# Cross attention of a perceiver block: the maxima run two blocks ahead and the work between head pairs is interleaved

## The diff under test

The last context block finds its own maxima of pair 0, between its value products. Context blocks 1 and 2 also find the maxima of pair 1 for blocks 0 and 1, from row buffers of their own. In attention the maxima run two blocks ahead, and the last two blocks of a pair work on the pair after the next. The first two key blocks are loaded within the context stage, and its stores are waited for only after the first loads of the attention stage were issued. Weight chunks are loaded one at a time at three places of a pair. The maxima are reduced and negated (now on ScalarE) ahead of a pair's last two blocks, and the last block issues the first scores of the next pair. Outputs and sums are copied in the first two blocks of the next pair; the reciprocals of pairs 0 to 2 are taken in halves in blocks 0 to 5 of pair 3, and that of pair 3 straight from the accumulators.

```diff
...
+        def earlier_units(b):
+
+            return TT * b + (2 * TT if not isinstance(b, int) or b >= 3 else TT if b == 2 else 0)
+
+        def late_pair(i, u):
+
+            b = 2 * i + u
+            if isinstance(b, int) and b in (1, 2):
+                return b - 1, 1
+            return (b, 0) if isinstance(b, int) and b == CTX_BLOCKS - 1 else None
...
+                    load_km(u, u, 0)
+                    if is_first(i):
+                        load_km(2 + u, u, 1)
...
+                    if not before_end(i, u, 1):
+                        for n in range(2):
+                            sp.wait_ge(stored[n], STORES * (HALF_BLOCKS - 1))
+                            k.load_k(sp, 0, n, n)
...
                 for u in range(2):
-                    sp.wait_ge(stored[u], STORES * HALF_BLOCKS)
-                    sp.wait_ge(km_in[u], 16 * len(KM_ROWS) * HALF_BLOCKS)
+                    sp.wait_ge(km_in[u], KM_IN * HALF_BLOCKS)
+                    sp.wait_ge(km_in[2 + u], KM_IN)
...
+                    def late_unit(j):
+                        if late:
+                            n, pair = late
+                            slot, loads = (2 + n, 1) if pair else (n % 2, HALF_BLOCKS)
+                            unit_max(earlier_units(b) + TT + j, pair, slot, j, loads if j == 0 else None)
...
                     values(i, u, 2)
+                    late_unit(2)
...
                     if more:
                         transposes(*nxt, 3)
                     values(i, u, 3)
+                    late_unit(3)
...
-                last = CTX_BLOCKS - 1
-                for j in range(TT):
-                    unit_max(TT + TT * last + j, 1, j, HALF_BLOCKS if j == 0 else None)
...
+        def max_block(p, b):
+
+            if isinstance(b, int) and b >= TURN:
+                return p + 2, b - TURN
+            return p + 1, b + 2
...
-                def load_weights(p):
-
+                def load_m(q, x, n):
+                    sp.dma_start(km[n][:], k.heads(q, max_memory(x))[:, 0]).then_inc(m_loaded[n], 16)
+
+                def load_weights(p, n):
+
+                    if not 1 <= p < PAIRS:
+                        return
                     if p > 1:
-                        sp.wait_ge(w_lo, PIECES * (p - 1))
-                    for n in range(STAGES):
-                        c = STAGES * (p - 1) + n
-                        w = ((k.xwo, k.wk[0], k.wq_l[0], k.wv[0], k.wo[0])[c] if c < 5
-                             else k.wf1[0, :, (c - 5) * D:(c - 4) * D])
-                        sp.dma_start(k.stage[:, n], w.rearrange("(c p) n -> p c n", p=P)).then_inc(w_staged, 16)
+                        sp.wait_ge(w_lo, PIECES * (p - 2) + CH * (n + 1))
+                    c = STAGES * (p - 1) + n
+                    w = ((k.xwo, k.wk[0], k.wq_l[0], k.wv[0], k.wo[0])[c] if c < 5
+                         else k.wf1[0, :, (c - 5) * D:(c - 4) * D])
+                    sp.dma_start(k.stage[:, n], w.rearrange("(c p) n -> p c n", p=P)).then_inc(w_staged, 16)
...
-                    load_m(1, b, (KB + b) % 2)
+                    load_v(0, b, b)
                 for b in range(2):
-                    load_k(0, b, b)
-                    load_v(0, b, b)
-                load_weights(1)
+                    load_m(1, b + 2, b)
+                for u in range(2):
+                    sp.wait_ge(k.stored[u], k.stores)
                 assert KB % 2 and PAIRS == 4
                 for p in range(PAIRS):
-                    with sp.Fori(0, (KB - 3) // 2) as i:
+                    for b in range(2):
+                        block_done(p, b, (p * KB + b) % 2)
+                    load_weights(p, 2)
+                    with sp.Fori(1, (KB - 5) // 2) as i:
                         for u in range(2):
                             block_done(p, 2 * i + u, (p * KB + u) % 2)
-                    for b in range(KB - 3, KB):
+                    load_weights(p + 1, 0)
+                    for b in range(KB - 5, KB):
                         block_done(p, b, (p * KB + b) % 2)
-                    if 1 <= p < PAIRS - 1:
-                        load_weights(p + 1)
+                        if b == KB - 3:
+                            load_weights(p + 1, 1)
...
+                def out_scale(p, half, total, raw):
+
+                    part = slice(half * TOK // 2, (half + 1) * TOK // 2)
+                    v.reciprocal(o_inv[:, part], total[:, part]).then_inc(out_inv, 1)
+                    dve.wait_ge(out_inv, 2 * p + half + 1)
+                    if p and not half:
+                        dve.wait_ge(oh_done, p)
+                        dve.wait_ge(ol_done, p)
+                    v.tensor_tensor(o_t[:, part], raw[:, part], o_inv[:, part], ALU.mult).then_inc(out_scaled, 1)
 
...
-                    with dve.Fori(0, KB - PIECES + 1 if p else KB) as b:
-                        block_work(b, False)
+                    if p == PAIRS - 1:
+                        for b in range(KB):
+                            if b == FIRST_PIECE + 1:
+                                dve.wait_ge(w_staged, 16 * STAGES * p)
+                            block_work(p, b, b > FIRST_PIECE)
+                            if b < 2 * p:
+                                n, half = b // 2, b % 2
+                                dve.wait_ge(pv_copied, n + 1)
+                                dve.wait_ge(sums_copied, n + 1)
+                                if n and not half:
+                                    out_low(n - 1)
+                                out_scale(n, half, o_sum[:, n, :], o_raw[:, n, :])
+                            if b == 2 * p:
+                                out_low(p - 1)
+                        weight_low(p, KB)
+                        continue
+                    with dve.Fori(0, FIRST_PIECE + 1 if p else TURN) as b:
+                        block_work(p, b, False)
                     if p:
...
-                        out_low(p - 2)
+                        with dve.Fori(FIRST_PIECE + 1, TURN) as b:
+                            block_work(p, b, True)
+                    pair_max(p + 1)
+                    for b in range(TURN, KB):
+                        block_work(p, b, p > 0)
                     if p:
-                        out_scale(p - 1)
...
+                def negate_maxima(p):
+
+                    act.wait_ge(rmax_done, p + 1)
+                    if p:
+                        act.wait_ge(rows_ready, p)
+                    a.activation(rneg[:], rmax[:], ACT.Copy, scale=-1.0 / M_UNIT).then_inc(rneg_done, 1)
+
...
+                def out_copy(p):
+                    act.wait_ge(pv_done, P_BUFS + (p + 1) * STEPS)
+                    a.activation(o_raw[:, p, :], pv[:], ACT.Copy).then_inc(pv_copied, 1)
+
+                def sums_copy(p):
+                    act.wait_ge(sums_ready, p + 1)
+                    a.activation(o_sum[:, p, :], side[:], ACT.Copy).then_inc(sums_copied, 1)
+
...
-                        exponentials(b)
+                            exponential(p, b, j)
+                            if p and b == 0 and j == 0:
+                                out_copy(p - 1)
+                            if p and b == 1 and j == 1:
+                                sums_copy(p - 1)
...
+                    for b in range(TURN, KB):
+                        for j in range(SUB):
+                            exponential(p, b, j)
+                            if j == 1:
+                                negate_maxima(p + 1) if b == TURN else row_maxima(p + 1)
+                        if p:
+                            weight_high(p, b)
...
-                def block_steps(p, i, u, last):
+                def block_steps(p, b, i=0):
+                    last = isinstance(i, int) and b == KB - 1
                     for j in range(0, SUB, 2):
                         for n in range(2):
                             if j + 2 < SUB:
-                                scores(p, i, u, j + 2 + n)
+                                scores(p, b, i, j + 2 + n)
                             elif not last:
-                                scores(p, i, u + 1, n) if u == 0 else scores(p, i + 1, 0, n)
-                        if p + 1 < PAIRS:
-                            tile_max(p + 1, i, u, j)
+                                scores(p, b + 1, i, n)
+                            elif p + 1 < PAIRS:
+                                if n == 0:
+                                    pe.wait_ge(rows_done, 2 * (p + 2))
+                                scores(p + 1, 0, 0, n)
+                        if isinstance(i, int) and b == 0 and j == 0:
+                            if p:
+                                pe.wait_ge(pv_copied, p)
+                            t_.matmul(pv[:], zero[:], k.q_hi[:, 0, :], start=True, stop=False)
+                        tile_max(p, b, i, j)
                         for n in range(2):
-                            weigh(p, i, u, j + n, last and j + n == SUB - 1)
```

(76 more changed lines are left out.)

271 lines of the change are left out of this document (133 added, 138 removed).

## What the kernel has to compute

```python
def _L0_xattn_ref(x, latents, gamma_x, beta_x, gamma_l, beta_l, Wq, Wkv, Wo):
    # x: context (1, 8192, 512); latents (1, 512, 512); 8 heads of 64
    xn = layer_norm(x, gamma_x, beta_x)
    ln = layer_norm(latents, gamma_l, beta_l)
    q = (ln @ Wq).reshape(b, m, h, d)
    ...
    k_x = rope_rotate_k(k_x)                      # keys of the context are rotated
    k = jnp.concatenate([k_x, k_l], axis=2)       # 8192 context + 512 latent tokens
    v = jnp.concatenate([v_x, v_l], axis=2)
    sim = jnp.einsum('bhid,bhjd->bhij', q, k)
    attn = jax.nn.softmax(sim, axis=-1)
    out = jnp.einsum('bhij,bhjd->bhid', attn, v)
    return out.transpose(...).reshape(b, m, INNER) @ Wo
...
x = x + _L0_xattn_ref(ctx_1024, _layernorm(x), ...)
x = x + _L0_attn_ref(_layernorm(x), ...)          # 8 layers of linear attention and feed-forward
x = x + _L0_ffn_ref(_layernorm(x), ...)           # 16 experts picked by token
```

## The kernel as it stood

| Figure | Before |
|---|---|
| median of three runs | 2335.05 us |
| time of the profiled execution | 2334.41 us |
| its span | 2332.6 us |
| TensorE busy | 2170.2 us (93%) |
| VectorE busy | 1659.8 us (71%) |
| ScalarE busy | 1099.6 us (47%) |
| GpSimd busy | 973.3 us (42%) |
| granted TensorE clock, mean | 0.976 |

### Its profile

One profiled execution on the slowest core, in us unless ns is written; L12 is line 12 of the kernel. 1 busy time (PEld: TensorE's weight loads), 2 busy tenths in 40 slices (PEclk: granted clock), 3 DMA queues, 4 the chain that ended last, 5 costly groups with the idle time before them and its releaser, 6 DMA issues. The chain is left out here.

```text
span 2332.6 us, 38439 instructions
## 1 busy us (share of the span) xinstructions
PE 2170.2 (93%) x12735; PEld 1094.4 (47%) x12735; DVE 1659.8 (71%) x2398; ACT 1099.6 (47%) x1718; POOL 973.3 (42%) x651
## 2 busy tenths in 40 slices
PE   6899999979999899899699999999999999999858
PEld 2344444423223233233365565757565575757433
DVE  6677777569979989869575766666575756667672
ACT  4122232234445445455364655656464655656343
POOL 0243444459889799788220402222220302222140
PEclk9999999989999999999899999999999999999979
DMA  3345444242222323322323333332333333342230
GB/s 115 134 141 176 144 155 168 98 154 88 88 72 90 115 88 93 119 84 79 112 78 111 84 125 100 127 118 91 111 98 109 100 127 100 117 128 73 94 109 19
DMA packets 159719, 252.63 MB, mean 108 GB/s; under 512 B 11382, under 2 KB 63862, under 8 KB 159606
## 3 DMA queue, kind: packets, MB, share of 16 engines
q1 hardware_dynamic: 159606, 250.96, 33.5%
HBM read 212.00 MB, written 36.70 MB: 107 GB/s over the span
## 5 line engine op out<-in xcount | busy, mean ns | idle before, releaser
L817 POOL TENSOR_TENSOR h_lo<-h_lo,probs 128x896 f32<-128x896 f32 (+1 forms) x272 | 543.9, 1999 | 58.2 <-ACT probs L929 38.1
L63 PE MATMUL l_mm<-l_xt_hi,wt_hi 128*128 128x256 f16 (+3 forms) x1568 | 413.5, 275 | 19.7 <-ACT hf L1574 11.5
L1218 POOL TENSOR_TENSOR l_rstd<-l_var_eps,neg_half 128x1 f32<-128x1 f32 x68 | 65.6, 965 | 840.0 <-DVE l_var_eps L1270 840.0
L65 PE MATMUL l_mm<-l_xt_hi,wt_lo 128*128 128x256 f16 (+3 forms) x1568 | 412.8, 275 | 1.2 <-issue 1.2
L64 PE MATMUL l_mm<-l_xt_lo,wt_hi 128*128 128x256 bf16 (+3 forms) x1568 | 413.3, 275 | 0.0
L929 ACT ACTIVATE probs<-sc 128x1024 f32<-128x1024 f32 x272 | 274.3, 1023 | 291.6 <-PE sc L977 238.4
L874 DVE TENSOR_TENSOR h_lo<-h_lo,probs 128x128 f32<-128x128 f32 (+1 forms) x272 | 300.2, 1103 | 23.9 <-ACT probs L929 22.9
L832 DVE TENSOR_REDUCE pmax<-mx 128x1024 f32 x204 | 249.1, 1221 | 41.1 <-PE mx L964 32.9
L988 PE MATMUL pv<-probs,vb 128*64 128x512 f32 x1088 | 268.5, 615 | 0.0
L976 PE MATMUL sc<-q_hi,ka 128*128 128x512 f16 x544 | 211.5, 389 | 12.9 <-DMA kh<-keys 5.6
L65 PE MATMUL l_tok<-wt_hi,h_lo 128*128 128x512 f16 x576 | 218.3, 379 | 0.0
(11 more groups left out here) (268 smaller groups left out, 3667.8 us busy)
## 6 DMA issues: line engine op xcount, KB each, us to landing
stage<-in_L_attn_Wf SPq DMA_DIRECT2D x64, 1024.0 KB, 5.2
keys<-wt_hi SPq DMA_DIRECT2D x136, 128.0 KB
ka<-keys SPq DMA_DIRECT2D x68, 256.0 KB, 3.2
vb<-values SPq DMA_DIRECT2D x68, 256.0 KB, 5.6
stage<-in_ctx SPq DMA_DIRECT2D x16, 1024.0 KB, 9.6
values<-wt_lo SPq DMA_DIRECT2D x16, 1024.0 KB
stage<-in_L_ffn_f SPq DMA_DIRECT2D x16, 1024.0 KB, 5.4
kh<-keys SPq DMA_DIRECT2D x68, 128.0 KB, 5.3
```

Of the source, the lines that this page charges most:

```text
L63: pe.matmul(out, lh, rh, start=first, stop=False, **kw)
L65: return pe.matmul(out, ll, rh, start=False, stop=last, **kw)
L817: g.tensor_tensor(sums[:, mine], sums[:, mine], probs[j][:, mine], ALU.add)\
```

## A guess before measuring

The prediction took TensorE to bound attention, with VectorE and GpSimd close behind, and its standstills at seams to be removable. It summed 9 + 21 + 5 - 1 - 4 = 30 us to 2305 us, range 2294 to 2317.

## Timing with the edit

The edit saved 1.7% of the run time.

The changed kernel takes 2296.66 us (median of 4 runs, 2295.0 to 2298.42), the kernel before 2336.41 us in the same runs. The ratio is 0.9831 with a 95% interval of 0.9814 to 0.9849: 39.7 us, or 1.7%, faster. The profiled execution has a span of 2293.7 us, 38.9 us shorter than before.

A forecast was written before the change was run, and what follows sets the result against it.

The forecast's parts named there:

- The largest term: Seams between head pairs in attention, where TensorE stands still: 21 us to go.
- two smaller terms: Context-to-attention seam, 9 us earlier less about 1 us for moved maxima units; and pair 3, 4 us lost.
- Between the pairs: Seams between head pairs: of 31 us beside the steps, about 8 stay, 21 go, 2 remain in new short waits.
- 31 us left over beside the steps: Span of 490 us from first score to last row of maxima, against 459 us for three pairs of 68 steps.
- 8 us of work that stays: Row transposes and row sums at the seams between pairs, about 8 us, were expected to remain.
- the step time of 2.28 us: Attention step time read from pair 2's window, used for pairs 1 and 2; pair 0 was given 2.20 us.
- The seam between context and attention: From last context product to first score: maxima between value products and keys loaded ahead bring the first score 9 us earlier.
- moved work: 8 maxima units going from attention to the context blocks, expected to cost about 1 us net.
- Pair 3: Three reciprocals with scaling, 15 us in all, fall into its first seven blocks on busy VectorE: 4 us lost.
- The last seam: Before the next stage's first product: one whole reciprocal moves into pair 3, one is halved without copies, 5 us less.
- The way to the other side: VectorE and ScalarE seam work holds up every pair's steps by 0.15 us, 41 us over 272 steps, giving 2346 us.

## Review

### Why the prediction was right in the main, and where its sum was off

The forecast was 2305 us, 30 us faster, from the seams where TensorE stands still; measured were 2296.7 us and 39.7 us, near the lower edge of the range of 2294 to 2317 us. The direction, the places and the signs of the terms held. The largest term was sized a third too small; two smaller terms missed the other way, by 3.6 us together.

**The main cause, shown.** The gain comes from the chain of dependent work between head pairs, which no longer stops TensorE and no longer brings its clock down. With that whole chain put back into the changed kernel (maxima reduced and negated after the last block, rows, first scores, row sums and copies in series) it took 2330.1 us, 33.4 us more than the changed kernel. Its pairs 0 to 2, each counted from its first product with the values to that of the next pair, took 160.4, 169.4 and 167.3 us, beside 159.2, 167.5 and 167.1 us before the change and 150.8, 156.8 and 154.5 us after it. The rebuilt chain is somewhat dearer than the old one: it ran more at half clock, and its third seam waits 4.3 us for the maxima where the old one waited 2.6 us.

The rival is that the steps inside a pair became faster. With the chain back and with matmuls on zeros put into its waits (fillers), the changed kernel needs 146.0, 150.4 and 146.2 us from a pair's first product with values to the first filler of the seam behind it, and the kernel before with the same fillers 145.7, 150.5 and 150.5 us. So the steps gave 4.3 us, in pair 2 alone, whose eight units of maxima were moved to the context stage. Of the 31.7 us won in the periods of pairs 0 to 2, about 10 are half clock (two paragraphs down) and 4.3 the moved units; that leaves some 17 us for the waits of the chain, as an estimate. The windows around the three seams of the kernel before hold 17.5 us without a matmul, those of the changed kernel 4.4 us.

**Between the pairs: 21 us forecast, 31.7 us measured.** This is the step that failed. The forecast took 31 us left over beside the steps and 8 us of work that stays. Two things were wrong in it. The span ended at the last row of maxima, at 977.3 us, so the second half of the third seam, 10.5 us to the first product with values at 987.84, was not in it; there TensorE stood still for 1.3, 1.2 and 1.1 us and ran the last 3 us at half clock, some 5 us that could go. And the step time of 2.28 us came from a window that began at 820 us, inside a stretch at half clock (its mean was 0.99), and was used for pair 1 as well. In 130 us at full clock in the midst of pairs 1 and 2 a step of the kernel before takes 2.24 us, so 136 steps were taken 5 us too long. By these estimates the two make up the missing 10.7 us.

**Half clock was no term of the sum, and was nearly a third of this gain.** In the kernel before, the granted clock fell to half of its full level (1.2 instead of 2.4 GHz) towards the end of each seam. At the first of them it fell at about 650.3 us, after TensorE had stood still for 2.0, 1.3, 1.2 and 0.5 us, the last time until 649.7 us. With fillers in these waits, and not one wait removed, the clock stayed at 1.00, the pairs took 9.9 us less and the kernel 15.6 us less. The same fillers in the kernel with the chain put back gave 9.5 us. The Trainium skill, page "TensorE: Matmul & The Clock Gate", section "What's actually happening", says that the gate is set "based on how busy the PE has been recently"; the trace agrees, with 0.82 to 0.84 in windows of 16 to 22 us around the seams before and 1.00 after. The forecast had the clock column in front of it, at 0.97 to 1.00 in long windows, where a stretch of 6 us hardly shows.

**No single link of the chain carries it.** With the rows of maxima and the next pair's first scores alone put back, the kernel was 6.6 us slower by the medians and 3.1 us by the spans, and the clock did not fall. Of the 33.4 us of the whole chain, 12 to 17 are half clock: 17.0 by the clock column, which also counts time without work, and about 12 to 13 by the fillers, which gave 9.5 us back and left up to 3.4 us at the third seam. That link is 3 to 7 us. The rest, 10 to 18 us, belongs to the late reduction, to row sums and copies ahead of the clearing, and to starting exponentials and steps anew; how it divides among them was not tried.

**The seam between context and attention: 9 us forecast less 1 for moved work, 6.8 us measured.** The first score came 7.5 us earlier and at full clock, then a new wait of 3.2 us for key rows gave a part back. With this seam alone put back the kernel took 2306.7 us, 10.1 us more; its first product with values came 9.6 us later, with a wait of 8.2 us for keys asked for late, at 480.3 us. The changed kernel asks for them at 469.7 us and does not wait. The Trainium skill, page "DMA: Bandwidth & Descriptors", section "Rules for kernel authors", advises to issue a transfer early and wait for its semaphore late; the trace agrees with these 8.2 us. So the seam itself gave about what was forecast. The eight moved units cost 5.7 us of the context stage: with this seam put back, it takes 364.1 us from the first maxima of the second block to those of the last, where the kernel before takes 358.4 us. In pair 2 they gave 4.3 us back. That is 1.4 us net, as forecast, but the cost stands in this term and the return in the one above.

**Pair 3: 4 us loss forecast, 6.4 us measured.** The reason held: VectorE is busy for 114.5 of 120 us there (958 to 1078 us). The traces show the path: ScalarE's conversion of a pair's outputs waits up to 4.3 us for VectorE's halved reciprocals and scaling, the exponentials stand behind it, and TensorE waits for these 0.4, 2.4 and 2.4 us, 5.2 us in all. Without the six half reciprocals (the outputs left unscaled) these waits of TensorE were gone, pair 3 took 125.8 instead of 131.3 us, and the kernel 2292.6 us, 4.1 us less. The forecast had left out the row sums of pair 2, 1.1 us of TensorE that moved into this pair.

**The last seam: 5 us forecast, 5.3 us measured**, between the last row sums and the first product of the next stage: 12.6 us before, 7.3 us after. Half clock follows it in both kernels (matmuls of 0.63 us), for 2.5 us before and 4.6 us after, so here nothing was won by the clock.

**The way to the other side**, steps held up by 0.15 us each, did not come: outside pair 3 the steps kept their pace, 2.17 us in pair 0 and 2.24 us in pairs 1 and 2 in both kernels.

### What to carry to other kernels

Where one engine bounds a loop, look at what it does between two runs of the loop, from the last product to the first one of the same kind, and take the whole distance, the restart and its clock with it. Here a chain of short waits cost more than their sum, because the clock fell after them; fillers in the waits are a quick test of that part, but interleaving the chain with the loop took away both. Work that is moved off a seam has a price where it lands: half of the reciprocals' time came back in a pair whose VectorE was full. Look there at what stands behind the moved work in an engine's program: here the exponentials stood behind a conversion that waited for it.

### What the runs showed of the hardware

- The granted clock fell after several short waits with matmuls between them. At the first seam of the kernel before they were 2.0, 1.3, 1.2 and 0.5 us long, and the matmuls after the first three still ran at full clock; it fell at about 650.3 us. Waits of 1.3, 1.3, 0.2 and 0.4 us at a seam, in the changed kernel with only rows and first scores put back, left it at 1.00.
- Matmuls with a stationary matrix of zeros held the clock up: 57 of them, in the waits of the kernel before, made it 15.6 us faster.
- Restoring a chain can cost more clock than the old kernel paid: with it back in the changed kernel the mean granted clock was 0.66 over 22 us and 0.63 over 21 us at the second and third seams, where the kernel before had 0.84. At the third the wait ahead of the rows of maxima was longer, 4.3 us in place of 2.6 us. At the second the waits up to there were nearly the same in both (1.7, 0.5 and 2.6 us), and yet the clock fell during the rows of maxima, which took 2.31 us in place of 1.47, and in the kernel before only at 817.5 us, with the first scores after 1.3, 1.2 and 1.1 us more of waiting. So the waits alone do not settle when it falls; why it fell earlier stays open.
